# A two-norm sequence layer on eight cores: the second norm's last two pieces put behind the gating product, first loads cut into parts, and the first gate weights loaded in another place

## Chip, cores and metric

One Trainium2 chip, all 8 NeuronCores. Each core computes one of the 8 sequences of the batch, with no exchange between cores. The metric is the device time of the slowest core in microseconds.

## What is computed

For each sequence of T = 2048 steps with D = 1024 features:

```python
xz = einsum('btd,ed->bte', x, Win);  xi, z = split(xz, 2)              # N = 2048 each
lam = exp(-8 * softplus(omega) * sigmoid(einsum('bti,ji->btj', xi, Wl) + bl))
v   = einsum('bti,ji->btj', xi, Wv) + bv
h0  = xi[:, 0]
h_t = lam_t * (h_{t-1} - 2 v_t (v_t . h_{t-1}) / (v_t . v_t)) + (1 - lam_t) * xi_t
a   = einsum('bti,di->btd', silu(z) * h, Wout)
y   = layernorm(x + a)                                                   # the first norm
q   = clip(round(y / scale), -127, 127) * scale
out = layernorm(y + einsum('bsi,oi->bso', q, w_ternary - 1) + bias)      # the second norm
```

## The kernel before

The recurrence is solved by chunks: 16 chunks (`NCH`) of 128 steps (`L`). All instructions are put into one list for each engine, in the order of the Python code; an engine works through its list in order, and every instruction carries the semaphore waits that it needs. All DMAs stand in SyncE's list (SP). There are three stages.

**In-projection.** Output tiles `ec` 0 to 31 (128 columns of `Win` each) are made from 8 blocks `dc` of x, every f32 operand split into a high part (`XH`, `WH`, masked) and a low part (`XL`, `WL`, the rest), three products each: 4 matmuls of 512 columns for each product, `mm_in`. Tiles 0 and 1 run side by side while x arrives: `load_x(dc)` brings 1 MB into one of two buffers `XRAW`, `split_x` masks it on VectorE (`XMSK`), copies the high part on ScalarE and subtracts on VectorE. `load_x(dc + 2)` waits for the subtraction of block `dc`.

**Gates.** 64 tiles `n` (two halves of the sequence, 16 column tiles, two kinds: forget and value), each 16 blocks `ic` of 6 matmuls (`mm_gate`). Weights arrive in two buffers `GRAW` (`load_g`) and are split into `GB` on ScalarE (high) and VectorE (low) by `split_g`. The operand `XI`, 16 blocks of 512 KB, is read back from memory by `load_xi`. Between in-projection and gates the list reads: load of weight tile 0, sixteen `load_xi`, load of weight tile 1, the two splits, the last output of the in-projection (`evac_in(31)`), load of weight tile 2. A one-off clearing of the recurrence's state (`t_state`, a memset of `A`, L523) that waits for the end of the in-projection stands before these splits on VectorE.

**Chunks.** The last loop, `c` from 1 to 18, works on several chunks at once: `mm_out(c-1, ic)`, the out-projection of chunk c-1, is TensorE's main row of work, 16 blocks `ic` of 6 matmuls, and the rest is put between the blocks:

- after `ic` 2: `g1` of `gated(c)`, the gating product `Z = W * Z` on VectorE and its high part `GHL` on ScalarE; `gram(c+1)`, 32 f32 matmuls over `A` and `K` that wait for the state that `scan(c)` left in `A`; `chain_prep(c+1)` on VectorE (first instruction `SCG`);
- after `ic` 5 to 12: `chain_step` 0 to 7, a triangular solve by squarings, each step a few small matmuls, a copy on ScalarE and an addition on VectorE (`XT`); after each step one `job()`;
- after `ic` 13: all jobs that are left, then `gamma(c+1)` (a matmul over `UB`, the profile's `SCG`, and `XT`) and `scan(c+1)` on VectorE (`W` times the matmul's result, an addition, the scan L607, the copy of the state into `A`, L609), then `turn(c-2)`: 8 transposes of `QB` on TensorE and the copy `XNT` on ScalarE;
- after `ic` 15: `evac_out` (ScalarE, `R`) and `mm_ffn(c-2)`, 16 matmuls over `XNT` and `WFF`.

The jobs are 10 for each `c` where all parts exist: two halves of the low part `GHL` (`g2`, `g3`), four pieces of the first norm of chunk c-2 (the residual sum into `R`, statistics, `Y` and quantising, `QB`), and four of the second norm of chunk c-3: the scaled sum from PSUM into `OUT` (L721), the sum with `Y`, `stats` (two `bn_stats` L661 and L662, `bn_aggr` L663, an addition L664, a square root on ScalarE), and `last` (reciprocal L668, the scaling of `OUT` L669, the store). Eight of them go to the places after `ic` 5 to 12; `stats` and `last` fall to `ic` 13, ahead of `scan(c+1)`:

```python
            if ic >= 5:
                job()
            if ic == 13:
                while jobs:
                    job()
                if ahead:
                    gamma(c + 1)
                    scan(c + 1)
                if 0 <= c - 2 < NCH:
                    turn(c - 2)
```

The functions in question, with their line numbers:

Of the kernel before, what the change touches and what calls it, by code (L numbers as in the profile page):

```python
# [15 lines left out]
D = 1024  # L16
# [38 lines left out]
def build():  # L55
# [148 lines left out]
    t_wl = {}  # L204
    t_wmm = [None] * (2 * NIC)

    def load_x(dc):
        t_raw[dc] = dma(XRAW[dc % 2][:, :], d_xfm[dc * 128:(dc + 1) * 128, :], "lx%d" % (dc % 2),
                        (t_xl[dc - 2],) if dc > 1 else ())

    def split_x(dc):
        s = dc % 2
        prev = (t_xh[dc - 1], t_xl[dc - 1]) if dc else ()
        t_m = dve(lambda e: e.tensor_scalar(XMSK[:, :], XRAW[s].bitcast(I32)[:, :], -4096, None,
                                            AL.bitwise_and), (t_raw[dc],) + prev)
        msk = XMSK.bitcast(F32)[:, :]
        t_xh[dc] = act(XH[dc][:, :], msk, AF.Copy, (t_m,))
        t_xl[dc] = tt(XL[dc][:, :], XRAW[s][:, :], msk, AL.subtract, (t_m,))

    def load_w(ec):  # L220
        t_wraw[ec] = dma(WRAW[ec % 2][:, :], d_win[ec], "lw%d" % (ec % 2),
                         (t_wl[ec - 2],) if ec > 1 else (), eng="sync")

    def split_w(ec):
        s = ec % 2
        prev = (t_wh[ec - 1], t_wl[ec - 1]) if ec else ()
        done = t_wmm[ec - 2] if ec > 1 else None
        t_m = dve(lambda e: e.tensor_scalar(WMSK[:, :], WRAW[s].bitcast(I32)[:, :], -4096, None,
                                            AL.bitwise_and), (t_wraw[ec],) + prev)
        msk = WMSK.bitcast(F32)[:, :]  # L230
        t_wh[ec] = act(WH[s][:, :], msk, AF.Copy, (t_m, done))
        t_wl[ec] = tt(WL[s][:, :], WRAW[s][:, :], msk, AL.subtract, (t_m, done))

    def mm_in(ec, dc):
        s = ec % 2
        b0 = 4 * s
        first = tuple(free[b0:b0 + 4]) if dc == 0 else ()
        wh = WH[s][:, dc * 128:(dc + 1) * 128]
        wl = WL[s][:, dc * 128:(dc + 1) * 128]
        tok = None  # L240
        for i, (lhs, rhs, ws) in enumerate(((wh, XH, (t_wh[ec], t_xh[dc]) + first),
                                            (wh, XL, (t_xl[dc],)),
                                            (wl, XH, (t_wl[ec],)))):
            for qt in range(4):
                tok = pe(pb[b0 + qt][:, :], lhs, rhs[dc][:, qt * 512:(qt + 1) * 512],
                         dc == 0 and i == 0, dc == NDC - 1 and i == 2,
                         ws if qt == 0 else (), inc=(i == 2 and qt == 3))
        return tok

    t_xst = [None] * NIC  # L250
# [32 lines left out]
    def prep(job):  # L283
        s = job % 2
        if job < NIC:
            t_l = dma(ORAW[s][:, :], d_wo[job], "lo%d" % s, (t_ocv[s], t_xl[NDC - 1]))
# [12 lines left out]
    load_x(0)  # L299
    load_w(0)  # L300
    load_w(1)
    load_x(1)
    dma(COLS[:, :], d_cols[:, :], "lc")
    dma(SCL[:, :], d_sc[:, :], "lc")
    dma(IDE[:, :], c_id[:, :], "lc")
    t_con = dma(CSL2[:, :], c_sl2[:, :], "lc")
    split_w(0)
    split_x(0)
    split_w(1)
    for dc in range(NDC):  # L310
        if dc:
            split_x(dc)
# [11 lines left out]
    t_c = dve(lambda e: e.memset(ONE[:, :], 1.0))  # L324
# [195 lines left out]
    def load_wo(ic):  # L520
        t_wo[ic] = dma(WO[ic][:, :], d_wos[ic], "lwo%d" % ic, (t_ximm[ic], t_rec[ic]) + t_oall_cv)

    t_state = dve(lambda e: e.memset(STATE, 0.0), (t_in_pe, t_out[0], t_out[1]))  # L523
    t_xt = {}
    t_dvp = {}
    t_ub = {}
# [302 lines left out]
    for c in range(1, NCH + 3):  # L829
        ahead = c + 1 < NCH  # L830
        out = c - 1 < NCH
        if c == 2:
            old[1] = tuple(t_gst[1]) + (t_gfree[1],)
            t_bfn = dma(BFN[:, :], d_bf[:, :], "lbf", old[1])
        if c < NCH:
            g1, g2, g3 = gated(c)
            jobs[:0] = [g2, g3]
        if 0 <= c - 2 < NCH:
            jobs += first_norm(c - 2)
        if 0 <= c - 3 < NCH:  # L840
# [24 lines left out]
        if 0 <= c - 2 < NCH:  # L865
# [66 lines left out]
```

How the kernel before makes its waits and increments, by code:

```python
            def body(e):  # L873
                for fn, need, s, by in q.ops[eng]:
                    for n, v in need:
                        e.wait_ge(sems[n], v)
                    ins = fn(e)
                    if s is not None:
                        ins.then_inc(sems[s], by)
```

## Time and profile before

| | us |
|---|---|
| median of 3 runs (lowest, highest) | 2704.52 (2701.24, 2780.37) |
| the profiled execution, its own time | 2681.28 |
| its span on the slowest core (core 0) | 2679.8 |
| spans of the 8 cores | 2672.4 to 2679.8 |
| TensorE busy (share of the span) | 2570.6 (96%) |
| VectorE busy | 1239.9 (46%) |
| ScalarE busy | 621.9 (23%) |
| granted TensorE clock, mean of core 0 | 0.985 |

Times in the profile count from the span's start. PE is TensorE's matmul row, PEld its weight loads, DVE is VectorE, ACT is ScalarE, SP is SyncE. A granted clock of 1.00 is 2.4 GHz, 0.50 is 1.2 GHz. A row of a timeline gives start, duration, engine, line, operation, destination and sources, and in brackets how long the engine had been idle before it and what ended that.

### The profile page before, as it was taken

Reading aid. Unit: us, or ns where it says so; the run is one execution under the profiler, and the core shown is the slowest. Engines: PE = TensorE matmul, PEld = TensorE weight load, DVE = VectorE, ACT = ScalarE, POOL = GpSimd, SP = SyncE. Lnnn points to the kernel's source line nnn. Section 1 sums busy time; section 2 is a strip of 40 time slices with the busy share of each in tenths; the row PEclk is TensorE's granted clock in tenths of the full one; section 3 lists DMA queues with packets and bytes.
Section 4 is the critical chain, followed back from the end, with each engine's and each line's share of the span. In section 5 each row is a group of like instructions: output and inputs, shape, how many; then the busy total and the mean of one; then the engine's idle time right before and its main releaser. Section 6 shows DMA issues by size and latency. Waiting matters only on the chain.

```text
span 2679.8 us, 30518 instructions; the slowest of 8 cores (2672.4 to 2679.8 us)
## 1 busy us (share of the span) xinstructions
PE 2570.6 (96%) x12099; PEld 1518.7 (57%) x12272; DVE 1239.9 (46%) x1419; ACT 621.9 (23%) x749; POOL 0.2 (0%) x4
## 2 busy tenths in 40 slices
PE   7999999999999999999999999999999898999996
PEld 6888888888644444444444444444445555555552
DVE  6222221110054545445454454454545677777775
ACT  3111121111132332323323223233232111111110
POOL 0000000000000000000000000000000000000000
PEclk9999999999999999999999999999999899999998
DMA  5344445443655254353484554535439975556621
GB/s 180 90 122 125 123 115 128 107 110 83 185 145 132 84 138 111 102 142 89 123 227 111 141 166 109 138 81 135 114 84 270 313 241 183 179 197 212 205 102 40
DMA packets 255117, 380.68 MB, mean 142 GB/s; under 512 B 8704, under 2 KB 205568, under 8 KB 231424
## 3 DMA queue, kind: packets, MB, share of 16 engines
q1 hardware_dynamic: 254976, 378.73, 49.4%
q8 instruction: 98, 1.61, 0.2%
q14 instruction: 43, 0.35, 0.0%
HBM read 242.38 MB, written 136.31 MB: 141 GB/s over the span
## 4 chain that ended last, share of the span: by engine, by line
PE 84%; DVE 11%; issue 2%; DMA 1%; SPq 1%; ACT 1%; DVEq 0%; ACTq 0%
PE pb L174 84%; DVE W L195 2%; DVE W L607 2%; DVE STT L661 1%; SPq L192 1%; DVE OUT L195 1%; DVE STT L662 1%; DMA W<-ws 1%; DVE OUT L721 1%; DMA LS<-ss 0%; DVE Y L669 0%; DVE R L690 0%; DMA WRAW<-w_in 0%; DVE XT L195 0%; DVE STT L663 0%
## 5 line engine op out<-in xcount | busy, mean ns | idle before, releaser
L174 PE MATMUL pb<-XI,GB 128*128 128x512 bf16 x6018 | 1326.6, 380 | 12.5 <-DVE GB L195 3.8
L174 PEld LDWEIGHTS pb<-XI,GB 128*128 128x128 bf16 x6144 | 602.0, 98 | 729.9 <-issue 12.9
L174 PE MATMUL pb<-WO,GHL 128*128 128x512 bf16 x1489 | 347.2, 379 | 4.1 <-ACT R L189 1.3
L174 PE MATMUL pb<-XH,WH 128*128 128x512 f32 x1024 | 274.7, 390 | 16.7 <-ACT XH L189 15.1
L174 PE MATMUL pb<-XL,WH 128*128 128x512 f32 x1024 | 274.5, 390 | 0.0
L174 PE MATMUL pb<-XH,WL 128*128 128x512 f32 x1024 | 274.3, 390 | 0.0
L174 PEld LDWEIGHTS pb<-WO,GHL 128*128 128x128 bf16 x1536 | 149.8, 99 | 151.8 <-issue 1.8
L174 PEld LDWEIGHTS pb<-XH,WH 128*128 128x128 f32 x1024 | 192.5, 188 | 57.0 <-issue 17.1
L189 ACT ACT_TABLE_LOAD x67 | 86.0, 1283 | 573.3 <-PE pb L174 558.1
L174 PEld LDWEIGHTS pb<-XL,WH 128*128 128x128 f32 x1024 | 192.8, 188 | 40.2
L174 PEld LDWEIGHTS pb<-XH,WL 128*128 128x128 f32 x1024 | 192.8, 188 | 40.1
L195 DVE TENSOR_TENSOR GB<-GRAW,GB 128x2048 bf16<-128x2048 f32 x64 | 146.5, 2289 | 40.2 <-ACT GB L189 37.8
L442 DVE SCALAR_TENSOR_TENSOR GNC<-GLS,GNC 128x1024 f32<-128x1024 f32 x32 | 39.2, 1225 | 233.4 <-ACT GLS L189 231.7
L189 ACT ACTIVATE GB<-GRAW 128x2048 bf16<-128x2048 f32 x64 | 121.7, 1901 | 54.6 <-PE pb L174 28.9
L174 PE MATMUL pb<-A,K 128*128 128x129 f32 x512 | 81.2, 332 | 42.5 <-DVE A L609 42.5
L189 ACT ACTIVATE GV<-pb,COLS 128x512 f32<-128x512 f32 x64 | 40.5, 684 | 338.6 <-PE pb L174 338.6
L174 PEld LDWEIGHTS pb<-A,K 128*128 128x128 f32 x512 | 78.7, 246 | 49.4 <-issue 49.3
L195 DVE TENSOR_TENSOR GGE<-GV,GGE 128x1024 f32<-128x1024 f32 x32 | 39.2, 1225 | 144.7 <-ACT GV L189 144.7
L441 DVE MEMSET GLS<- 128x1 f32 x16 | 0.9, 59 | 225.9 <-ACT GLS L189 225.9
L195 DVE TENSOR_TENSOR XOUT<-pb,XOUT 128x512 bf16<-128x512 f32 x64 | 39.8, 684 | 120.1 <-ACT XOUT L189 120.0
L195 DVE TENSOR_TENSOR OOUT<-ORAW,OOUT 128x1024 bf16<-128x1024 f32 x16 | 19.6, 1226 | 160.5 <-ACT OOUT L189 160.5
L189 ACT ACTIVATE PP<-pb 128x256 f32<-128x256 f32 (+1 forms) x112 | 39.3, 351 | 206.2 <-PE pb L174 121.7
(91 smaller groups left out, 1656.8 us busy)
## 6 DMA issues: line engine op xcount, KB each, us to landing
GRAW<-w_l SPq DMA_DIRECT2D x32, 1024.0 KB, 12.3
GRAW<-w_v SPq DMA_DIRECT2D x32, 1024.0 KB, 11.6
WRAW<-w_in SPq DMA_DIRECT2D x32, 512.0 KB, 8.5
xis<-XOUT SPq DMA_DIRECT2D x16, 1024.0 KB, 6.3
zs<-ZOUT SPq DMA_DIRECT2D x16, 1024.0 KB, 7.7
XI<-xis SPq DMA_DIRECT2D x32, 512.0 KB, 12.4
ks<-GGE SPq DMA_DIRECT2D x32, 512.0 KB, 3.4
as_<-GRE SPq DMA_DIRECT2D x32, 512.0 KB, 4.3
```

Of the source, the lines that this page charges most:

```text
L174: return q.do("tensor", lambda e: e.matmul(out, lhsT, rhs, start=start, stop=stop), waits, inc)
L189: return q.do("scalar", lambda e: e.activation(out, src, func, **kw), waits)
L192: return q.do(eng, lambda e: e.dma_start(dst, src), waits, sem=sem, by=16)
L195: return dve(lambda e: e.tensor_tensor(out, a, b, op), waits)
L441: t_ls = dve(lambda e: e.memset(gls[:, 0:1], 0.0), (t_ls,))
L442: t_n = dve(lambda e: e.scalar_tensor_tensor(gnc[:, :], gls[:, :], -1.0, gnc[:, :], AL.add, AL.mult), (t_ls, t_x))
L607: t_use["S", c] = dve(lambda e: e.tensor_tensor_scan(W[:, :], LS[:, :], W[:, :], 0.0, AL.mult, AL.subtract), (t_e, t_ld["S", c]))
L661: dve(lambda e: e.bn_stats(st[:, 0:6], src[:, 0:512]), (tok(),))
L662: t = dve(lambda e: e.bn_stats(st[:, 6:12], src[:, 512:1024]))
L721: t = dve(lambda e, cs=cs, oh=oh: e.scalar_tensor_tensor(o[:, cs], pb[oh][:, :], SCL[:, :], BFN[:, cs], AL.mult, AL.add), (t_use["F", c], ...
```

## The change

Four things are changed.

1. In the chunk loop up to `keep` jobs stay in the list at `ic` 13: none for c < 3, two for c from 3 to 15 (these are the second norm's `stats` and `last`), four for c of 16 and more. What is left over is run in the next turn of the loop after `ic` 2, behind `g1` and ahead of `gram` and `chain_prep`; where there is no scan to come (c of 15 and more) it is run at the end of `ic` 13, behind `turn`. The order within the 10 jobs is the same.
2. The first loads: x block 0 in four parts, block 1 in two, each with its own semaphore; the two first weight tiles in a part of 128 columns (all that `dc` 0 needs) and the rest. `split_x` and `split_w` work part by part, and `mm_in` waits part by part, also for its four PSUM banks. `load_w(0)`'s small part is issued first. A copy on ScalarE that needs no load stands at the head of its list.
3. `split_g(0)` stands right behind `load_g(0)`; `load_g(1)` is issued behind block 10 of the sixteen `load_xi` and no longer behind block 15; `load_g(2)` is issued before, and `split_g(1)` behind, `evac_in(31)`.
4. The memset of the state stands in the gate loop at n = 40.

```diff
@@ first loads
+    def cut(dc):
+        n = {0: 4, 1: 2}.get(dc, 1)
+        return [slice(i * T // n, (i + 1) * T // n) for i in range(n)]
     def load_x(dc):
+        t_raw[dc] = [dma(XRAW[dc % 2][:, c], d_xfm[dc * 128:(dc + 1) * 128, c],
+                         "lx%d" % (dc % 2) + (str(i) if dc < 2 else ""),
+                         (t_xl[dc - 2][-1],) if dc > 1 else ())
+                     for i, c in enumerate(cut(dc))]
...
+    WCUT = (slice(0, 128), slice(128, D))
...
@@ mm_in
             for qt in range(4):
+                ws = (tw if qt == 0 else None, tx[qt * n // 4] if tx else None,
+                      free[b0 + qt] if dc == 0 else None)
...
@@ start of the program
+    t_one = dve(lambda e: e.memset(ONE[:, :], 1.0))
+    act(VVD[:, :], ONE[:, :], AF.Copy, (t_one,))
+    load_w(0, 0)
     load_x(0)
-    load_w(0)
-    load_w(1)
+    load_w(1, 0)
+    load_w(0, 1)
+    load_w(1, 1)
     load_x(1)
...
-    split_w(0)
+    split_w(0, 0)
     split_x(0)
-    split_w(1)
+    split_w(1, 0)
+    split_w(0, 1)
+    split_w(1, 1)
@@ before the gates
-    t_state = dve(lambda e: e.memset(STATE, 0.0), (t_in_pe, t_out[0], t_out[1]))
+    t_state = None
...
     load_g(0)
+    split_g(0)
     for ic in range(NIC):
         load_xi(0, ic)
-    load_g(1)
-    split_g(0)
+        if ic == 10:
+            load_g(1)
+    load_g(2)
+    evac_in(2 * NIC - 1)
     split_g(1)
-    evac_in(2 * NIC - 1)
-    load_g(2)
...
         if n == 40:
+            t_state = dve(lambda e: e.memset(STATE, 0.0), (t_in_pe, t_out[0], t_out[1]))
@@ chunk loop
+        rest = len(jobs)
         if c < NCH:
             g1, g2, g3 = gated(c)
-            jobs[:0] = [g2, g3]
+            new = [g2, g3]
...
-            jobs += first_norm(c - 2)
+            new += first_norm(c - 2)
...
-            jobs += second_norm(c - 3)
+            new += second_norm(c - 3)
+        if c == 1:
+            jobs, rest = new + jobs, 0
+        else:
+            jobs += new
+        fresh = len(jobs) - rest
+        keep = 0 if c < 3 else 2 if c < NCH else 4
...
                 if c < NCH:
                     g1()
+                while len(jobs) > fresh:
+                    job()
                 if ahead:
                     gram(c + 1)
                     chain_prep(c + 1)
...
-            if ic >= 5:
+            if ic >= 5 and len(jobs) > keep:
                 job()
             if ic == 13:
-                while jobs:
+                while len(jobs) > keep:
                     job()
                 if ahead:
                     gamma(c + 1)
                     scan(c + 1)
                 if 0 <= c - 2 < NCH:
                     turn(c - 2)
+                while jobs and not ahead:
+                    job()
```

## Rows read from the trace of the kernel before

**Rows 1.** Windows, scan to scan: range, length, busy by engine, PEclk, DMA share, GB/s.
```profile
2185.96:2223.54 37.58, 34.25 (x190) 21.44 (x192) 27.94 (x41) 6.56 (x13) 0.00 (x0) 0.95 0.58 196
...
2561.51:2599.05 37.54, 34.21 (x190) 21.39 (x192) 27.94 (x42) 6.56 (x13) 0.00 (x0) 0.95 0.37 140
```

**Rows 2.** Chain of waits, one piece of one period: start, us, what.
```profile
2440.41 0.69 DVE STT L661
```

**Rows 3.** Timeline of that period: start, us, engine, line, operation, tiles, idle before.
```profile
2416.20 5.36 PE L174 MATMUL pb<-A,K 128*128 128x129 f32 x32 [2.62 <-DVE A L609]
2416.22 2.29 DVE L195 TENSOR_TENSOR Z<-W,Z 128x2048 f32<-128x2048 f32 x1 [0.17 <-DVE A L609]
...
2421.78 0.29 DVE L195 TENSOR_TENSOR SCG<-pb,IDE 128x128 f32<-128x128 f32 x1 [3.27 <-PE pb L174]
...
2422.84 0.35 DVE L551 SCALAR_TENSOR_TENSOR PP<-pb,DVN,CSL 128x128 f32<-128x128 f32 x1
...
2439.67 0.38 PE L174 MATMUL pb<-XT,SCG 128*128 128x128 f32 x2
...
2443.62 3.61 PE L174 MATMUL pb<-WFF,XNT 128*128 128x512 bf16 x16 [0.53 <-ACT XNT L189]
2443.66 2.28 DVE L195 TENSOR_TENSOR W<-W,pb 128x2048 f32<-128x2048 f32 x1
```

**Rows 4.** A window of 1.5 us inside the gram of that period, columns as Rows 1.
```profile
2417.30:2418.80 1.50, 1.50 (x9) 1.50 (x9) 1.22 (x1) 0.19 (x1) 0.00 (x0) 0.50 0.44 93
```

**Rows 5.** TensorE's timeline of the period before the second norm's first chunk.
```profile
2143.84 0.38 PE L174 MATMUL pb<-XT,SCG 128*128 128x128 f32 x2
...
2154.47 3.81 PE L174 MATMUL pb<-A,K 128*128 128x129 f32 x32
...
2176.60 0.38 PE L174 MATMUL pb<-XT,SCG 128*128 128x128 f32 x2
```

**Rows 6.** Timeline behind the last scan, TensorE and one ScalarE row.
```profile
2617.95 0.61 PE L178 MATMUL pb<-IDB,QB 128*128 128x128 bf16 x8 [2.40 <-DVE QB L692]
...
2623.88 5.30 PE L174 MATMUL pb<-WFF,XNT 128*128 128x512 bf16 x16 [2.73 <-ACT XNT L189]
...
2659.04 1.01 PE L178 MATMUL pb<-IDB,QB 128*128 128x128 bf16 x8 [5.25 <-DVE QB L692]
...
2663.71 1.01 ACT L189 ACTIVATE XNT<-pb 128x1024 bf16<-128x1024 bf16 x1
...
2664.97 5.39 PE L174 MATMUL pb<-WFF,XNT 128*128 128x512 bf16 x16 [4.92 <-ACT XNT L189]
```

**Rows 7.** Timeline of the program's start.
```profile
9.77 0.69 DVE L228 TENSOR_SCALAR WMSK<-WRAW 128x1024 int32<-128x1024 int32 x1 [9.77 <-DMA WRAW<-w_in]
...
15.08 2.05 PE L174 MATMUL pb<-XH,WH 128*128 128x512 f32 x4 [15.08 <-ACT XH L189]
...
46.16 1.93 ACT L189 ACTIVATE XH<-XMSK 128x2048 fp32r<-128x2048 f32 x1 [4.60 <-DVE XMSK L214]
...
50.08 1.07 PE L174 MATMUL pb<-XH,WH 128*128 128x512 f32 x4
```

**Rows 8.** DMA issues of the whole span: tiles, count, KB each, median us to landing.
```profile
out<-OUT SPq DMA_DIRECT2D x16, 512.0 KB, 2.6
...
wfs<-OOUT SPq DMA_DIRECT2D x8, 256.0 KB, 2.0
```

**Rows 9.** Timeline of the first two gate tiles.
```profile
718.75 21.70 PE L174 MATMUL pb<-XI,GB 128*128 128x512 bf16 x91 [2.04 <-DVE GB L195]
...
740.56 1.91 ACT L189 ACTIVATE GB<-GRAW 128x2048 bf16<-128x2048 f32 x1 [28.95 <-PE pb L174]
...
767.73 1.26 ACT L189 ACTIVATE GV<-pb,COLS 128x512 f32<-128x512 f32 x2 [0.21 <-PE pb L174]
```

**Rows 10.** DMA issues from 722 to 724.5 us: the last three blocks of XI.
```profile
XI<-xis SPq DMA_DIRECT2D x3, 512.0 KB, 14.0
```

**Rows 11.** The page's costliest group: matmuls of all 64 gate tiles, count, busy us.
```profile
L174 PE MATMUL pb<-XI,GB 128*128 128x512 bf16 x6018 | 1326.6, 380 | 12.5 <-DVE GB L195 3.8
```

More of the change, by code:

```diff
@@ L205, in build @@
     t_wmm = [None] * (2 * NIC)
+    def cut(dc):
+        n = {0: 4, 1: 2}.get(dc, 1)
+        return [slice(i * T // n, (i + 1) * T // n) for i in range(n)]
     def load_x(dc):
-        t_raw[dc] = dma(XRAW[dc % 2][:, :], d_xfm[dc * 128:(dc + 1) * 128, :], "lx%d" % (dc % 2),
-                        (t_xl[dc - 2],) if dc > 1 else ())
+        t_raw[dc] = [dma(XRAW[dc % 2][:, c], d_xfm[dc * 128:(dc + 1) * 128, c],
+                         "lx%d" % (dc % 2) + (str(i) if dc < 2 else ""),
+                         (t_xl[dc - 2][-1],) if dc > 1 else ())
+                     for i, c in enumerate(cut(dc))]
@@ L211, in split_x @@
     def split_x(dc):
         s = dc % 2
[L213 to L222, printed above, removed]
@@ L224, in split_w @@
-    def split_w(ec):
+        prev = (t_xh[dc - 1][-1], t_xl[dc - 1][-1]) if dc else ()
+        t_xh[dc], t_xl[dc] = [], []
+        for c, t_r in zip(cut(dc), t_raw[dc]):
+            t_m = dve(lambda e, c=c: e.tensor_scalar(XMSK[:, c], XRAW[s].bitcast(I32)[:, c], -4096,
+                                                     None, AL.bitwise_and), (t_r,) + prev)
+            msk = XMSK.bitcast(F32)[:, c]
+            t_xh[dc].append(act(XH[dc][:, c], msk, AF.Copy, (t_m,)))
+            t_xl[dc].append(tt(XL[dc][:, c], XRAW[s][:, c], msk, AL.subtract, (t_m,)))
@@ L225, in split_w, with load_w @@
+    WCUT = (slice(0, 128), slice(128, D))
+    def load_w(ec, part=None):
+        if part is not None:
+            c = WCUT[part]
+            t_wraw[ec, part] = dma(WRAW[ec % 2][:, c], d_win[ec][:, c], "lw%d%d" % (ec % 2, part))
+        else:
+            t_wraw[ec, 0] = dma(WRAW[ec % 2][:, :], d_win[ec], "lw%d" % (ec % 2), (t_wl[ec - 2, 1],))
+    t_mask = ()
+    def split_w(ec, part=None):
+        nonlocal t_mask
         s = ec % 2
-        prev = (t_wh[ec - 1], t_wl[ec - 1]) if ec else ()
+        c = slice(0, D) if part is None else WCUT[part]
+        k = part or 0
@@ L227, in split_w @@
         done = t_wmm[ec - 2] if ec > 1 else None
[L228 to L232, printed above, removed]
+        t_m = dve(lambda e: e.tensor_scalar(WMSK[:, c], WRAW[s].bitcast(I32)[:, c], -4096, None,
+                                            AL.bitwise_and), (t_wraw[ec, k],) + t_mask)
@@ L234, in mm_in @@
+        msk = WMSK.bitcast(F32)[:, c]
+        t_wh[ec, k] = act(WH[s][:, c], msk, AF.Copy, (t_m, done))
+        t_wl[ec, k] = tt(WL[s][:, c], WRAW[s][:, c], msk, AL.subtract, (t_m, done))
+        t_mask = (t_wh[ec, k], t_wl[ec, k])
+        t_wh[ec, 1], t_wl[ec, 1] = t_mask
     def mm_in(ec, dc):
@@ L236, in mm_in @@
         b0 = 4 * s
-        first = tuple(free[b0:b0 + 4]) if dc == 0 else ()
+        k = 1 if dc else 0
         wh = WH[s][:, dc * 128:(dc + 1) * 128]
         wl = WL[s][:, dc * 128:(dc + 1) * 128]
+        n = len(t_xh[dc])
         tok = None
-        for i, (lhs, rhs, ws) in enumerate(((wh, XH, (t_wh[ec], t_xh[dc]) + first),
-                                            (wh, XL, (t_xl[dc],)),
-                                            (wl, XH, (t_wl[ec],)))):
+        for i, (lhs, rhs, tw, tx) in enumerate(((wh, XH, t_wh[ec, k], t_xh[dc]),
+                                                (wh, XL, None, t_xl[dc]),
+                                                (wl, XH, t_wl[ec, k], None))):
             for qt in range(4):
+                ws = (tw if qt == 0 else None, tx[qt * n // 4] if tx else None,
+                      free[b0 + qt] if dc == 0 else None)
                 tok = pe(pb[b0 + qt][:, :], lhs, rhs[dc][:, qt * 512:(qt + 1) * 512],
                          dc == 0 and i == 0, dc == NDC - 1 and i == 2,
-                         ws if qt == 0 else (), inc=(i == 2 and qt == 3))
+                         ws, inc=(i == 2 and qt == 3))
         return tok
@@ L285, in prep @@
         if job < NIC:
-            t_l = dma(ORAW[s][:, :], d_wo[job], "lo%d" % s, (t_ocv[s], t_xl[NDC - 1]))
+            t_l = dma(ORAW[s][:, :], d_wo[job], "lo%d" % s, (t_ocv[s], t_xl[NDC - 1][-1]))
             hi, lo = OOUT[s][:, 0:D], OOUT[s][:, D:2 * D]
@@ L323, in build @@
     t_wom = dve(lambda e: e.tensor_scalar_mul(WOMN[:, :], WOM2[:, :], -1.0), (t_e,))
-    t_c = dve(lambda e: e.memset(ONE[:, :], 1.0))
     t_c = dve(lambda e: e.tensor_copy(IDB[:, :], IDE[:, :]), (t_con,))
@@ L366, in load_xi @@
             if ic < 2:
-                ws = (t_xl[NDC - 1], t_xh[NDC - 1])
+                ws = (t_xl[NDC - 1][-1], t_xh[NDC - 1][-1])
             else:
@@ L734, in second_norm @@
         return first, second, stats, last
-    t_pat = dma(PAT[:, :], c_pat[:, :], "lp", (t_wh[2 * NIC - 1], t_wl[2 * NIC - 1]))
+    t_pat = dma(PAT[:, :], c_pat[:, :], "lp", (t_wh[2 * NIC - 1, 1], t_wl[2 * NIC - 1, 1]))
     load_g(0)
+    split_g(0)
     for ic in range(NIC):
         load_xi(0, ic)
-    load_g(1)
-    split_g(0)
+        if ic == 10:
+            load_g(1)
+    load_g(2)
+    evac_in(2 * NIC - 1)
     split_g(1)
-    evac_in(2 * NIC - 1)
-    load_g(2)
     toks = []
@@ L834, in build @@
             t_bfn = dma(BFN[:, :], d_bf[:, :], "lbf", old[1])
+        rest = len(jobs)
         if c < NCH:
             g1, g2, g3 = gated(c)
-            jobs[:0] = [g2, g3]
+            new = [g2, g3]
+        else:
+            new = []
         if 0 <= c - 2 < NCH:
-            jobs += first_norm(c - 2)
+            new += first_norm(c - 2)
         if 0 <= c - 3 < NCH:
-            jobs += second_norm(c - 3)
+            new += second_norm(c - 3)
+        if c == 1:
+            jobs, rest = new + jobs, 0
+        else:
+            jobs += new
+        fresh = len(jobs) - rest
+        keep = 0 if c < 3 else 2 if c < NCH else 4
         for ic in range(NIC):
```

## The prediction

> **What bounds the kernel now.** I read the spans and clocks of the cores first (all eight within 0.3%, so one core speaks for all), then the busy time of each engine by stage, then the chain of waits, then timelines where the chain leaves TensorE. The in-projection and the gates are TensorE's own time at full clock, apart from their first microseconds. The chunk stage is not. It repeats every 37.55 us, eleven times from scan to scan, with TensorE busy 34.2 us and a granted clock of 0.95 [rows 1]. The chain passes there through the second norm's statistics on VectorE [rows 2]: they start at 2440.41, and `W` times gamma's result, the first step of the next scan, starts only at 2443.66, although the matmul that it needs was issued at 2439.67 and takes 0.38 [rows 3]. So the scan, the state and with it the next `gram` are 3.25 us later than the solve requires. TensorE shows it as 2.62 us of idleness before `gram` and 0.53 before the feed-forward matmuls, whose operand `XNT` stands behind the same norm's square root in ScalarE's order [rows 3]. After the longer gap the clock stands at 0.50, the 1.2 GHz level [rows 4], and `gram` takes 5.36 us; in the one period where no second norm stood before the scan it took 3.81, and that period, gamma to gamma, lasted 32.76 us [rows 5].
>
> **The chunk loop.** `stats` and `last`, 3.25 us of VectorE, go behind `g1`, where VectorE now waits 3.27 us for `gram` [rows 3]. No instruction is added. What the move does:
>
> - The scan starts at 2440.41 of this period, where VectorE ends the sum into `OUT`.
> - VectorE's loop: today `gram` follows the start of `W` times gamma by 37.54 - (2443.66 - 2416.20) = 10.08 us. From `gram` to the new start of the scan are 24.21, less 5.36 - 3.81 = 1.55 at full clock. Sum 24.21 - 1.55 + 10.08 = 32.74.
> - TensorE's loop: the period of rows 5, which had the solve, the first norm and the matmuls complete, 32.76.
> - Both agree, so almost no gap is left for the clock to fall in. I take 32.85, 4.70 less than today, and 11 x 4.70 = **51.7**. Bounds: only the two gaps go and `gram` stays slow, 11 x 3.15 = 34.7; the full 32.74 is reached, 52.9.
>
> The cover of the moved pair: the gating product starts with `gram` and takes 2.29, the pair ends 2.35 + 3.25 = 5.6 after `gram`'s start, whereas a full-clock `gram` is over after 4.0. So `chain_prep`, queued behind the pair on VectorE, is 1.6 late. Its result `PP` comes 1.41 after its start (2422.84 + 0.35 - 2421.78), at 7.0, and the first solve step stands on TensorE behind three blocks of `mm_out`, 18 matmuls of 3.61 / 16 = 0.226 (rows 3), at 8.0. That leaves 1.0; without this cover the 1.6 would be paid in each period (a rival). ScalarE: the square root now stands behind `GHL`'s copy, and the next copy behind it belongs to that first step, so it has the same cover. SP: the store of `OUT` stands ahead of the loads of `K` and `A` and holds them 1.6 us; they have most of a period to land. The two loads queued after the scan move with it. DMA share rises from 0.58 to about 0.66 with the shorter period.
>
> **Behind the last scan.** Three waits of TensorE stand there [rows 6]. The 0.53 before the feed-forward goes as above. The 2.40 before `turn` waits for `QB`: its work starts 3.25 earlier with the scan, and loses 1.1 of that to the held pair (3.25 less the some 2.1 in which VectorE waits for `GHL`, a copy of the shape that takes 1.91 in rows 9), while TensorE is 0.53 earlier; 2.40 - 2.15 + 0.53 = 0.8 stays. The 2.73 waits for `XNT` behind the second norm's square root; with the norm behind `turn` it goes, and 5.30 becomes 3.61 at full clock. Sum 0.53 + 1.6 + 2.73 + 1.69 = **6.5**. For the last chunk `XNT` starts at 2663.71, though its transposes end at 2660.05: **3.6**. In both places the norm itself still ends before the next work that needs VectorE. Bounds: 5 and 11 for the two together.
>
> **The start.** TensorE starts at 15.08, after the mask of the first weights had waited for its load until 9.77 [rows 7]. With 64 KB of weights and a quarter of x in front it can start near 7. That gain isn't kept: in the sixth block the high part is ready at 48.09 and used at 50.08, so only 2.0 us of slack lie between TensorE and the chain of loads, each of which waits until a buffer is split. How much earlier these loads run the trace doesn't show. From above: the 8 us of the earlier start. From below: four loads become ten; 512 KB land in 2.6 us and 256 KB in 2.0 [rows 8], so some 1.4 us of each don't depend on size; if six such parts came one after the other, 8.4 us, less the slack, would be lost: -6.4. The slack plus some 3 us by which the first split buffer comes free earlier gives **5.0**, and I stay there, since the first four loads were in flight together and all but the last had arrived when TensorE started. The Trainium skill, "DMA: Bandwidth & Descriptors", section "Bandwidth", says to batch transfers to 1 MiB or more, and in its anatomy of one DMA it gives a fixed 2.0 us for each; six of these in a row would turn my 5.0 into a loss of some 10 us, 2647 in all. No row here shows them in a row.
>
> **Into the gates.** TensorE begins tile 0 near 716, waits 2.04 us for the low part (VectorE had been held by the memset), and the second tile ends at 767.5 [rows 9]. A tile at full clock is 1326.6 / 64 = 20.73 [rows 11], so two would end at 757.5: 10.0 are lost to gaps and to low clock after them. Not all returns. The weights of tile 1 land at 740.5 [rows 9], 2.5 us behind the last `XI`, which lands near 738 [rows 10]. Put in front of five blocks they make the last block land at 740.5, and tile 0, which would otherwise be through at 736.7, ends one block (1.3) later, at 741.8. Tile 1, without a wait, ends at 762.5: **5.0**. Bounds: 2.8, if the five blocks come 1 us later still and a gap before block 11 brings low clock; 10.0, if memory delivers faster. The memset later and the early copy on ScalarE cost below 0.1 in places where those engines idle.
>
> **Sum.** 51.7 + 6.5 + 3.6 + 5.0 + 5.0 = 71.8. Against the profiled execution's 2681.28 this is 2609.5. The timed runs stand 23.2 above it (2704.52), and I carry that over: **2632** (2632.7).
>
> **Rivals.**
>
> - *`gram` stays slow.* A gap just long enough remains in each period. Then 34.7 instead of 51.7: 2650. For it: the two loops balance to 0.02 us, so any delay opens a gap. Against it: 3.81 in rows 5. Chance 0.12.
> - *The held pair delays the solve.* VectorE becomes the bound; 1.6 x 11 = 17.6: 2650. Against it: 1.0 us of cover is left. Chance 0.08.
> - *The two transitions give nothing*, as the x loads' chain and the `XI` loads set their own pace: 2643. Chance 0.11.
> - *The cut loads come one after the other* (the page's rule): -6.4 instead of 5.0, 2644. Against it, the overlap of the first loads. Chance 0.05.
> - *Slower than before: the low clock lasts beyond `gram`.* Place: the blocks between `gram` and gamma, some 20 us at full clock. Price: each microsecond of that work run at 1.2 GHz takes one more. It decides once more than 6.5 us of it per period are affected (the 4.7 and a share of 20.1 / 11 from the rest). With 10 us the period is 42.85, 11 x 5.3 = 58 lost, 20 won elsewhere: 2743. For it: a gap of 2.62 had brought the fall. Against it: the gaps get shorter, and after them full clock was back within `gram` or soon after. Chance 0.04.
> - That the pair isn't moved at all is excluded by counting: from c = 3 ten jobs face eight places and two stay.
>
> **Chances and range.** The forecast, 2618 to 2642, has 0.60. 2% is 54 us, about what a measurement of this kernel can tell from no change: below 2650.4 is faster. The first two rivals lie on that line, half of their 0.20 beyond it: 0.60 + 0.11 + 0.05 + 0.10 = 0.86. I take 0.04 off since the 23.2 between the runs and the profile is carried over untested: 0.82 faster, 0.14 within, 0.04 slower. Range 2614 to 2651: above it takes in all cases but the slow one; below, the upper bounds together (52.9 + 11 + 8 + 10 = 82, 2623) and some 9 us by which that 23.2 might shrink.
>
> **What would show it.** Right: the scan's first product directly behind the sum into `OUT`; no idle time before `gram` or the feed-forward beyond 0.3 us; `gram` at 3.8; 32.7 to 33.1 from scan to scan at a granted clock near 1.00; `chain_prep` after the held scaling; the last feed-forward some 3.6 closer to its transposes; TensorE's start near 7 and a wait before block 11 of the first gate tile. Wrong: a solve step that waits for `PP`, a clock of 0.50 anywhere between two scans, idle time before the blocks of x at the start as long as what was won.

## The result and the profile after

The changed kernel takes **2612.23 us** (median of 4 runs, 2611.26 to 2685.19). The longest, in which the cores of one die (cores 0 to 3, or 4 to 7) were granted a lower clock, and runs like it of all kernels below, are left out of what follows: 2611.26 to 2612.31 remain. The kernel before took 2702.88 in that comparison, a ratio of **0.9666 [0.9647, 0.9685]**. The profiled executions stand 69.1 apart, 2681.28 and 2612.16, where the sum of the prediction had 71.8. The forecast of 2632 was 20 us too high, and 2612.23 lies just below its range of 2614 to 2651: the sum held, and the 23.2 us that were put on top of it did not.

The changed kernel's page, first section (busy us, share of the span, instructions; the slowest core):

```profile
span 2610.4 us, 30745 instructions; the slowest of 8 cores (2603.0 to 2610.4 us)
PE 2562.2 (98%) x12272; PEld 1504.5 (58%) x12272; DVE 1239.4 (47%) x1431; ACT 625.1 (24%) x756; POOL 0.2 (0%) x4
```

Means over the eight cores of the two profiled executions, between marks read from the timelines, and what the prediction had for the same stretch (by these marks 3.25 of its tail belong to the row above, since the scan itself moves 3.25 towards gamma):

| stretch, us | before | after | change | predicted |
|---|---|---|---|---|
| to the first gate matmul | 715.45 | 713.13 | -2.3 | -5.0 |
| from there to the first out-projection matmul | 1351.05 | 1347.33 | -3.7 | -5.0 |
| from there to the fourth scan | 79.91 | 80.08 | +0.2 | 0 |
| fourth to last scan, 12 periods | 449.89 | 391.42 | -58.5 | -51.7 - 3.25 |
| last scan to the end | 80.72 | 74.22 | -6.5 | -10.1 + 3.25 |
| span | 2677.02 | 2606.19 | -70.8 | -71.8 |

**One period.** Windows of the changed kernel, columns as in [rows 1]: from one turn to the next, and 1.5 us inside `gram`, for [rows 4]:

```profile
2171.82:2204.37 32.55, 32.55 (x194) 19.92 (x192) 27.76 (x42) 6.68 (x13) 0.00 (x0) 1.00 0.69 227
2182.80:2184.30 1.50, 1.50 (x16) 1.50 (x15) 1.50 (x1) 0.00 (x0) 0.00 (x0) 1.00 0.56 82
```

Here TensorE is busy for all of the 32.55 at full clock, 1.00 in both windows; in [rows 1] it was 34.2 of 37.55 at 0.95. The chain of waits (start, us, what), which went through VectorE's statistics in [rows 2], stays on TensorE:

```profile
2164.97 6.84 PE pb L174 x39
2171.82 0.45 PE pb L178 x8
2172.26 17.64 PE pb L174 x98
```

The timeline shows why:

```profile
2170.86 1.22 DVE L195 TENSOR_TENSOR OUT<-OUT,Y 128x1024 f32<-128x1024 f32 x1
2171.43 0.39 PE L174 MATMUL pb<-XT,SCG 128*128 128x128 f32 x2
2172.00 2.28 DVE L195 TENSOR_TENSOR W<-W,pb 128x2048 f32<-128x2048 f32 x1
2174.69 3.62 PE L174 MATMUL pb<-WFF,XNT 128*128 128x512 bf16 x16
2177.21 4.42 DVE L636 TENSOR_TENSOR_SCAN W<-LS,W 128x2048 f32<-128x2048 f32 x1 [0.17 <-DVE W L195]
2182.04 3.65 PEld L174 LDWEIGHTS pb<-A,K 128*128 128x128 f32 x32 [0.34 <-issue]
2182.07 3.81 PE L174 MATMUL pb<-A,K 128*128 128x129 f32 x32
2184.30 0.69 DVE L690 BATCH_NORM_STATS2 STT<-OUT 128x6 f32<-128x512 f32 x1
2186.86 0.81 DVE L698 TENSOR_SCALAR OUT<-OUT,STT 128x1024 f32<-128x1024 f32 x1
2187.58 0.28 DVE L195 TENSOR_TENSOR SCG<-pb,IDE 128x128 f32<-128x128 f32 x1
2188.63 0.35 DVE L580 SCALAR_TENSOR_TENSOR PP<-pb,DVN,CSL 128x128 f32<-128x128 f32 x1
2189.74 0.27 PE L178 MATMUL pb<-IDE,PP 128*128 128x128 f32 x1
```

Against [rows 3]: `W` times gamma's result follows the sum into `OUT` at once and starts 0.57 after gamma's matmul (3.99 before); `gram` and the feed-forward have no idle time of PE ahead of them (2.62 and 0.53 before); `gram` takes 3.81 in place of 5.36, as in [rows 5], and does so in all eleven periods; the statistics and the scaling of `OUT` stand behind `Z`, and `chain_prep`'s `SCG` behind those. `PP` ends at 2188.98, 0.76 before the first solve step wants it. The scans:

```profile
L636 DVE TENSOR_TENSOR_SCAN W<-LS,W x16: 4424/4425/4425, 2032.9 to 2536.1; 128x2048 f32<-128x2048 f32 x16
```

From the fifth scan (2177.21, above) to the last (2536.1) are 358.9, 11 x 32.63; [rows 1] gave 11 x 37.55. That is 54.2 won.

**Behind the last scan**, TensorE and one ScalarE row, for [rows 6]:

```profile
2556.01 0.61 PE L178 MATMUL pb<-IDB,QB 128*128 128x128 bf16 x8 [0.69 <-DVE QB L721]
2559.04 3.62 PE L174 MATMUL pb<-WFF,XNT 128*128 128x512 bf16 x16
2592.87 1.01 PE L178 MATMUL pb<-IDB,QB 128*128 128x128 bf16 x8 [5.60 <-DVE QB L721]
2593.98 1.02 ACT L189 ACTIVATE XNT<-pb 128x1024 bf16<-128x1024 bf16 x1 [4.97 <-PE pb L178]
2595.26 5.68 PE L174 MATMUL pb<-WFF,XNT 128*128 128x512 bf16 x16 [1.38 <-ACT XNT L189]
```

The 2.40 before `turn` is 0.69 (0.8 foretold), the 2.73 is gone, and the last feed-forward follows its transposes with 1.38 of idleness in place of 4.92.

**The start**, for [rows 7], and **the gates**, for [rows 9]:

```profile
8.36 0.77 PE L174 MATMUL pb<-XH,WH 128*128 128x512 f32 x1 [8.36 <-ACT XH L189]
20.10 0.70 PE L174 MATMUL pb<-XH,WH 128*128 128x512 f32 x2 [1.15 <-ACT XH L189]
22.03 0.86 PE L174 MATMUL pb<-XH,WH 128*128 128x512 f32 x2 [1.23 <-ACT XH L189]
```

```profile
715.42 14.66 PE L174 MATMUL pb<-XI,GB 128*128 128x512 bf16 x66
733.82 36.48 PE L174 MATMUL pb<-XI,GB 128*128 128x512 bf16 x156 [3.74 <-DMA XI<-xis]
763.92 1.27 ACT L189 ACTIVATE GV<-pb,COLS 128x512 f32<-128x512 f32 x2 [8.56 <-PE pb L174]
```

TensorE starts 6.7 sooner (7.1 in the mean of the cores) and waits again for the second block of x. Behind that wait it is slower too: from 20 to 26 us its mean clock on this core is 0.72, where the kernel before has 1.00.

```profile
20.00:26.00 6.00, 4.67 (x13) 3.44 (x14) 5.37 (x5) 2.97 (x2) 0.00 (x0) 0.72 0.53 194
```

The parts were in flight together, issued from 1.5 to 5.5 us and landed from 7.0 to 19.3: in the DMA issues of the first 30 us (tiles, count, KB each, median us to landing) a quarter took as long as a whole block later, and the halves behind the quarters more than twice that ([rows 8] have 2.0 for 256 KB, but for stores, and in another stage).

```profile
XRAW<-x_fm SPq DMA_DIRECT2D x3, 1024.0 KB, 6.0
XRAW<-x_fm SPq DMA_DIRECT2D x4, 256.0 KB, 6.1
XRAW<-x_fm SPq DMA_DIRECT2D x2, 512.0 KB, 13.5
```

The wait before block 11 of the first gate tile is there as foretold, and longer; a window of four us behind it shows the clock at 0.60, and the second tile ends at 763.9, not at 762.5. The last three blocks of `XI` take 15.6 to land (14.0 in [rows 10]). The group of [rows 11] has 3.8 of idleness ahead of it. The 12.5 of [rows 11] can't be set beside that: on core 0 of the kernel before, 126 of the 6144 matmuls are not on record, and 6.2 of its 12.5 lie behind 800 us, where the six cores with complete records show no idleness at all. On core 7, where all are on record in both kernels, 6.6 became 3.8 (below, the window behind the wait, then core 7 before and after):

```profile
736.00:740.00 4.00, 4.00 (x13) 1.46 (x12) 0.78 (x1) 0.00 (x0) 0.00 (x0) 0.60 1.03 357
```

```profile
L174 PE MATMUL pb<-XI,GB 128*128 128x512 bf16 x6144 | 1331.5, 379 | 6.6 <-DVE GB L195 3.4 <-ACT GB L189 3.1
L174 PE MATMUL pb<-XI,GB 128*128 128x512 bf16 x6144 | 1332.4, 380 | 3.8 <-DMA XI<-xis 3.7
```

### The profile page after: what moved, and what is told of

Same layout as the page of the kernel before. It is cut to its first block, busy times and chain, and to the rows that moved or that the text cites. A ratio compares the mean times of both kernels' runs of the same rounds, so it can differ in the third digit from the quotient of the medians.

```text
span 2610.4 us, 30745 instructions; the slowest of 8 cores (2603.0 to 2610.4 us)
## 1 busy us (share of the span) xinstructions
PE 2562.2 (98%) x12272; PEld 1504.5 (58%) x12272; DVE 1239.4 (47%) x1431; ACT 625.1 (24%) x756; POOL 0.2 (0%) x4
## 4 chain that ended last, share of the span: by engine, by line
PE 93%; DVE 3%; DMA 1%; SPq 1%; issue 1%; ACT 0%; DVEq 0%; ACTq 0%
PE pb L174 93%; SPq L192 1%; DVE W L195 1%; DVE W L636 1%; DMA XI<-xis 1%; DMA XRAW<-x_fm 1%; PE pb L178 0%; DVE STT L690 0%; DVE STT L691 0%; DVE OUT L750 0%; DVE Y L698 0%; DVE OUT L195 0%; DVE R L719 0%; DVE XT L195 0%; DVE R L195 0%
## 5 line engine op out<-in xcount | busy, mean ns | idle before, releaser
L174 PE MATMUL pb<-WO,GHL 128*128 128x512 bf16 x1536 | 356.5, 379 | 1.3 <-ACT R L189 1.3
L174 PE MATMUL pb<-XH,WH 128*128 128x512 f32 x1024 | 277.0, 391 | 12.9 <-ACT XH L189 12.5
L195 DVE TENSOR_TENSOR WL<-WRAW,WMSK 128x1024 fp32r<-128x1024 f32 (+2 forms) x34 | 39.5, 1163 | 120.5 <-PE pb L174 117.1
L189 ACT ACTIVATE ZOUT<-pb 128x512 f32<-128x512 f32 x64 | 33.1, 604 | 235.3 <-PE pb L174 235.3
## 6 DMA issues: line engine op xcount, KB each, us to landing
XI<-xis SPq DMA_DIRECT2D x32, 512.0 KB, 11.3
```

The costliest lines, as they stand in the source:

```text
L174: return q.do("tensor", lambda e: e.matmul(out, lhsT, rhs, start=start, stop=stop), waits, inc)
L189: return q.do("scalar", lambda e: e.activation(out, src, func, **kw), waits)
L195: return dve(lambda e: e.tensor_tensor(out, a, b, op), waits)
```

## Experiments

Two questions were put to the chip: where do the 20 us between sum and time lie, and are the terms of the sum what the prediction said.

**The chunk part alone** (the kernel before with part 1 of the change; the diff is the chunk loop's, above).

> The kernel before with the change of the chunk loop alone (the pair stats and last held behind the gating product), start and gates as before. Both theories: the profiled execution is 64 us shorter than the 2681.3 of before (54 in the periods, 10 behind the last scan), about 2617. Theory A (the some 20 us by which the timed runs of the kernel before stand above its profiled execution are TensorE at 1.2 GHz after the gap before gram, for longer than in the profiled execution): with the gap the 20 us go as well, timed 2617 to 2620, ratio 0.968. Theory B (the 20 us belong to the launch, the start or the gates and have nothing to do with the gap): timed 2637, ratio 0.976.

Measured: 2614.88, 2615.61 and 2616.89, a ratio of 0.9755 [0.9737, 0.9772]; a period has 32.55 us of which TensorE is busy for 32.54:

```profile
2177.00:2209.55 32.55, 32.54 (x192) 19.80 (x190) 27.76 (x42) 6.68 (x13) 0.00 (x0) 1.00 0.69 226
```

The kernel before took 2679.5 to 2682.8 in nine runs on this chip, its profiled time without the 20 us, and 2691.16 in a tenth, in which cores 6 and 7 were granted 0.975 and 0.977. So part 1 is worth some 66, and all else 2 to 5. The time is close to theory A's and the ratio is theory B's: between the two this run can't decide, since the 20 us that they are about are not there.

**The first loads alone** (part 2 on the kernel before).

> The kernel before with the cut first loads alone. Profiled execution 1 to 4 us shorter than before, since the first matmul comes 7 us earlier but the second block of x lands 3 to 4 us later. Theory A: the gap before gram is still there, so the timed runs stay some 20 us above the profiled one, about 2700, ratio 0.999. Theory B with the start as the place: timed and profiled agree near 2679, ratio 0.991. The forecast's own size for this part was 5.0 us.

Measured: a ratio of 0.9995 [0.9976, 1.0014]; four runs between 2675.9 and 2680.2, and one of 2689.17 with cores 6 and 7 at 0.976 and 0.977. By the ratio nothing can be told from zero, and its interval reaches from 6 us won to 4 lost. The spans of single cores say more: over all runs, the dies whose four cores were all granted 0.984 or more have a mean span of 2674.4 (64 spans), and those of the kernel before 2677.2 (88 spans). That is 2.8.

**The gates' order alone** (parts 3 and 4 on the kernel before).

> The kernel before with the gates' part alone (weight tile 1 loaded behind block 10, the memset moved, the order of the splits). Profiled execution 4 to 5 us shorter than before. Theory A: timed runs still some 20 us above that, about 2698, ratio 0.998. Theory B with the gates as the place: timed and profiled agree near 2677, ratio 0.990.

No ratio came of it. In the profiled run (2691.54) cores 4 to 7 had a clock of 0.977; the other four had spans of 2674.5 to 2677.1, 2675.5 in the mean against 2677.0 in the kernel before, and 1348.8 from the first gate matmul to the first out-projection matmul against 1351.05. So some 2 us. Over all its executions, counted as for the first loads alone, the mean span is 2674.7 (20 spans) for 2677.2.

The profile also shows what such a lower mean clock is made of. Cores 4 to 7 have it in one stretch of the chunk loop, from about 2125 to 2285 us, and there it is 0.81 throughout, not only behind a gap; `gram` has 0.5 of idleness ahead of it there in place of 2.6. In the profiled run of the first loads alone, itself a long one (2781.28), cores 6 and 7 have 0.81 from 20 to 700 us, in the in-projection, where TensorE hardly waits, while cores 4 and 5 of the same die have 1.00 there. The two windows (core 4 of this run, core 6 of that one):

```profile
2160.00:2200.00 40.00, 39.20 (x190) 22.80 (x192) 28.17 (x41) 6.68 (x13) 0.00 (x0) 0.81 0.48 167
```

```profile
20.00:700.00 680.00, 678.49 (x2581) 562.95 (x2581) 137.60 (x161) 114.12 (x162) 0.00 (x0) 0.81 0.32 102
```

So this is another lowering than the fall to 0.50 behind the gap ahead of `gram`, and it needs no gap.

**The gap ahead of `gram` filled** (on the kernel before).

```diff
+                if ahead and c >= 3:
+                    for i in range(10):
+                        pe(pb[5][:, :], GHL[(c - 1) % 2][:, 0:128], WO[0][:, 0:512], True, True)
                 if ahead:
                     gram(c + 1)
```

> The kernel before with ten matmuls of 512 columns more in each chunk from 3 to 14, on TensorE ahead of gram, over operands that are in place and into a PSUM bank that nothing reads: 2.16 of the 2.62 us of the gap are filled, nothing else is changed and the scan is as late as before. Theory A: the clock no longer falls, gram takes 3.8 instead of 5.4, each period is 1.5 us shorter; profiled execution 2664, timed also about 2664 (ratio 0.986), so extra work makes the kernel 38 us faster in the timed runs. Theory B: profiled 2664, timed 2685 (ratio 0.993). If the gap's length alone mattered and not the clock: 2681 and 2702, ratio 1.000.

Measured: 2664.57 in one run, the profiled one, 17 less than the kernel before, with more work. (The mean span of the dies with every core at 0.984 or more, 20 spans from all its runs, is 2660.3 for 2677.2, also 17.) A window of one period, and `gram` in the timeline:

```profile
2332.00:2368.00 36.00, 35.01 (x203) 20.82 (x202) 27.95 (x42) 6.56 (x13) 0.00 (x0) 1.00 0.59 205
```

```profile
2336.85 3.81 PE L174 MATMUL pb<-A,K 128*128 128x129 f32 x32 [0.46 <-DVE A L609]
```

The window is core 0's, the row core 4's. The state arrives no sooner, but the gap is 0.46 instead of 2.62, `gram` is back at 3.81, and the period is 35.99: the low clock alone had cost 37.55 - 35.99 = 1.56 of each period, the 1.55 of the prediction. Theory A has this clock last longer in some executions of the kernel before. No run shows that: the lowered clock that was caught in profiles is the 0.81 above, and the kernel before had no such 20 us on this chip.

**The changed kernel again, on a second chip.**

> The changed kernel once more, beside the kernel before on the same chip. In the first comparison the kernel before took 2702.9 us while its profiled execution took 2681.3; on the chip of the first experiments it took 2679.5 to 2682.8. If the 20 us between the two belong to the chip or hour of that first comparison (first theory), the changed kernel comes out at 2610 to 2615 here and the kernel before at 2679 to 2683, a ratio of 0.974. If they belong to the kernel before (rival: a lower clock behind the gap ahead of gram, present in some executions only), the kernel before is found again near 2700 in part of its executions and the ratio falls towards 0.967.

Measured: 2611.48, 2612.57, 2613.7, 2614.52, and the kernel before 2681.41 to 2682.61 in nine runs: **0.9743 [0.9729, 0.9756]**. The first theory holds. What the other value was, a later comparison on this same chip showed. There seven runs of the kernel before were at 2678.97 to 2682.42 or at 2702.71 and 2704.06, and the spans and granted clocks of the eight cores were, in the two:

```
2702.71  spans 2701.2 2699.6 2677.6 2675.9 2675.4 2674.6 2677.9 2675.2   clocks 0.976 0.975 0.986 0.986 0.986 0.986 0.986 0.986
2704.06  spans 2700.6 2702.5 2680.6 2675.4 2674.6 2670.7 2676.9 2680.8   clocks 0.974 0.974 0.986 0.986 0.987 0.988 0.986 0.985
```

Two cores of eight were granted less, and took some 24 us longer than the rest. The same befell variants of the changed kernel: the one with the first loads undone (2612.59 and 2612.91, but 2632.71 with cores 6 and 7 at 0.984 and 0.982, 2634.64 with cores 0 and 1 at 0.983), and the one with two late products below. So it isn't a property of the kernel before.

**VectorE later by 1.2 and by 2.4** (on the changed kernel; `range(2)`, chained, in the second).

```diff
                 if ahead:
+                    if c >= 3:
+                        for _ in range(1):
+                            tt(PAT[:, :], PAT[:, :], PAT[:, :], AL.mult)
                     gamma(c + 1)
                     scan(c + 1)
```

> The changed kernel, with one product of PAT with itself (128x1024, some 1.2 us of VectorE) put ahead of gamma and the scan in each chunk turn from c = 3 on, whose result is not used. If TensorE has no slack (the two loops balance), the scan and with it gram come 1.2 later. Theory one, the gap ahead of gram is all that is lost and the clock stays full: a period of 33.75 instead of 32.55, 11 x 1.2 = 13 more, 2625. Theory two, a gap of 1.2 already brings the low clock into gram: 1.55 on top, a period of 35.3, 30 more, 2642. If there was slack: less than 13.

> As the run with one late product, with two of them, one behind the other: 2.4 us ahead of the scan. Theory one (full clock): a period of 35.0, 11 x 2.4 = 27 more, 2639. Theory two (low clock behind the gap): 36.5, 43 more, 2655. In the kernel before a gap of 2.62 ahead of gram went with a clock of 0.50 in gram, so theory two is the likelier here; the two runs together tell between which gaps the fall lies.

Measured: 2624.67 to 2626.66 (0.979 [0.9772, 0.9808]) and 2648.6 and 2650.5, with a third run of 2670.23 in which cores 0 and 1 had 0.98 (0.9904 [0.9872, 0.9937], that run included). A window from gamma to gamma and `gram` with one product late:

```profile
2169.99:2203.68 33.69, 32.69 (x193) 19.89 (x192) 28.91 (x43) 6.67 (x13) 0.00 (x0) 1.00 0.67 216
```

```profile
2181.76 3.81 PE L174 MATMUL pb<-A,K 128*128 128x129 f32 x32 [1.00 <-DVE A L638]
```

and with two late, two periods that follow each other:

```profile
2170.11:2205.13 35.02, 32.68 (x193) 19.91 (x192) 30.14 (x44) 6.67 (x13) 0.00 (x0) 1.00 0.62 211
2205.13:2241.78 36.65, 34.32 (x193) 21.53 (x192) 30.22 (x44) 6.67 (x13) 0.00 (x0) 0.95 0.61 202
```

```profile
2183.21 3.81 PE L174 MATMUL pb<-A,K 128*128 128x129 f32 x32 [2.34 <-DVE A L638]
2218.22 5.45 PE L174 MATMUL pb<-A,K 128*128 128x129 f32 x32 [2.33 <-DVE A L638]
```

One product of 1.22 costs 1.13 in each period: VectorE's loop had 0.09 of slack, and "the two loops agree" is shown. Theory one holds at a gap of 1.00, where `gram` stays at full clock. At 2.34 both theories are half right: periods of 35.01 and of 36.65 take turns, with the same gap and the clock falling in every second `gram` only.

**`chain_prep` later by 1.2** (on the changed kernel).

```diff
+                if ahead and c >= 3:
+                    tt(PAT[:, :], PAT[:, :], PAT[:, :], AL.mult)
                 if ahead:
                     gram(c + 1)
                     chain_prep(c + 1)
```

> The changed kernel with the same product of PAT with itself (1.2 us of VectorE), this time behind the moved pair and ahead of chain_prep. By the trace of the changed kernel PP is complete some 0.75 us before TensorE comes to the first solve step; the prediction had 1.0 of cover. With that cover 0.3 to 0.5 per period would show as a wait of the first solve step, 11 x 0.4 = 4 to 5 us, 2617. If there is no cover, the whole 1.2 is paid, 13 us, 2626; if the solve has more slack than the trace shows, nothing, 2613.

Measured: 2617.84 and 2618.74, a period of 33.10 (the window from gamma to gamma), and the first solve step waits:

```profile
2204.00:2237.10 33.10, 32.74 (x193) 19.84 (x191) 28.90 (x43) 6.68 (x13) 0.00 (x0) 1.00 0.67 223
```

```profile
2220.15 1.22 DVE L195 TENSOR_TENSOR PAT<-PAT 128x1024 f32<-128x1024 f32 x1
2222.82 0.30 PE L178 MATMUL pb<-IDE,PP 128*128 128x128 f32 x1 [0.36 <-DVE DVP L582]
```

Of 1.22 the period pays 0.55, so 0.67 were covered. The held pair's cover exists, and is a third smaller than the 1.0 foretold.

**The gates' order undone, the first loads undone** (each on the changed kernel).

> The changed kernel with the part before the gates put back (weights of gate tile 1 behind all sixteen blocks of XI, memset before the splits). The prediction gave this part 5.0 us, so this kernel would take 2617 to 2619 beside the 2612 to 2614 of the changed kernel; the two traces show 3.7 between first gate matmul and first out-projection matmul as the mean of the cores, so 2616 to 2617. If the wait before block 11 has eaten all of it, 2612 to 2614.

> The changed kernel with the first loads put back in one piece each. The prediction gave the start 5.0 us: 2617 to 2619. By the traces the first gate matmul came 2.3 us sooner as the mean of the cores and 0.5 on the slowest: 2613 to 2616. If the cut loads lose behind what they win in front (the run with this part alone gave a ratio of 0.9995), 2612 to 2614 or less.

Measured: 2612.2 to 2614.0 in four runs, and 2612.59 and 2612.91 in two, where the changed kernel had 2611.48 to 2614.52: neither can be told from nothing in the time (the ratios, 0.972 [0.967, 0.9769] and 0.9757 [0.9693, 0.9822], are wide because runs of the kind shown above are in them). In the means of the cores the stretches were, against 713.23 and 1348.36 in the changed kernel's own run on this chip: gates undone 712.94 and 1349.94; loads undone 715.47 and 1348.35. So the loads are worth 2.2 ahead of the first gate matmul and the order 1.6 behind it. Of that the mean span of the cores keeps 1.3 and 0.5 (2609.42 and 2608.62 for 2608.12). With the gates' order undone TensorE waits 2.04, 2.93 and 0.53 in the first two tiles on core 0; over the cores on which all 6144 matmuls are on record its idleness ahead of gate matmuls is 5.5 in the mean, and 4.2 with the order of the change.

**The blocks of `XI` first** (on the changed kernel; `store` is the store of output tile 30, the last but one of the in-projection).

```diff
+            if ec == 2 * NIC - 2:
+                held.append(store)
+            else:
+                store()
...
-    t_pat = dma(PAT[:, :], c_pat[:, :], "lp", ...)
     load_g(0)
     split_g(0)
     for ic in range(NIC):
         load_xi(0, ic)
         if ic == 10:
             load_g(1)
     load_g(2)
+    held.pop()()
+    t_pat = dma(PAT[:, :], c_pat[:, :], "lp", ...)
     evac_in(2 * NIC - 1)
```

> The changed kernel, with the store of the last output tile but one of the in-projection and the load of PAT held until behind the load of gate tile 2, so that they no longer stand in front of the sixteen loads of XI. If the wait of 3.74 us before block 11 of the first gate tile and the low clock behind it (0.55 to 0.60 from 732 to 740) come from the place of these blocks in the list, the blocks land some 5 us earlier, that wait goes and 4 to 7 us are won, 2606 to 2609. If memory delivers at its own pace there (rival), the blocks land as before and the time stays within 1 us.

Measured: **2604.58 to 2605.66**, 0.9714 [0.97, 0.9727], where the changed kernel had 0.9743 beside the same runs of the kernel before. The first 277 gate matmuls on record, close to three tiles, run without a pause, and the window over the first two tiles has full clock:

```profile
715.33 59.96 PE L174 MATMUL pb<-XI,GB 128*128 128x512 bf16 x277
```

```profile
715.33:757.50 42.17, 42.17 (x197) 19.17 (x197) 16.03 (x14) 15.20 (x15) 0.00 (x0) 1.00 0.75 227
```

The last block of `XI` lands at 727.6 in place of 739.7. The place in SP's list decided, not memory's pace: here 9.4 of the 10.0 of the prediction's upper bound are had (1341.67 between the two marks of the table, mean of the cores, for 1351.05), and on the six cores with all gate matmuls on record no idleness is left ahead of them.

**The start cut differently** (on the kernel with `XI` first: x block 0 in two parts, block 1 whole, the loads of four small constants behind the loop over the blocks of x).

```diff
-        n = {0: 4, 1: 2}.get(dc, 1)
+        n = {0: 2}.get(dc, 1)
```

> The kernel with XI first (2605.5), with x block 0 in two parts in place of four, block 1 whole, and the four small constant loads put behind the loop over the x blocks. If what the blocks of x lose behind the start comes from the number of loads in front of them, they land sooner, and 1 to 2 us are won: 2603 to 2605. If the four parts are what lets TensorE start near 8, and the loads behind are held by the buffers alone, TensorE starts later and nothing is won or 1 to 2 are lost.

Measured: **2602.66 to 2603.88**, the fastest of all kernels here, 2 us below the one that it changes. TensorE starts at 9.38 and waits once for the second block:

```profile
9.38 1.19 PE L174 MATMUL pb<-XH,WH 128*128 128x512 f32 x2 [9.38 <-ACT XH L189]
11.64 1.19 PE L174 MATMUL pb<-XH,WH 128*128 128x512 f32 x2 [1.07 <-ACT XH L189]
20.68 1.31 PE L174 MATMUL pb<-XH,WH 128*128 128x512 f32 x4 [2.32 <-ACT XH L189]
```

The first gate matmul comes at 712.73 in the mean of the cores and at 714.7 on the last (712.89 and 715.3 with four parts): the two parts start TensorE 1.4 later in the mean of the cores and lose nothing by it, since the second block of x lands 1.9 sooner (16.3 for 18.2). Where the 2 us come from is not shown: the mean span of the cores in the two profiles differs by 0.6 (2599.72 for 2600.33).

## Why the prediction was right, and where it failed

- **The step that failed** is the last of the sum: "The timed runs stand 23.2 above it (2704.52), and I carry that over". The sum itself, 2609.5, is within 3 us of the 2612 measured. The 23 us belonged to the executions, not to the kernel: in two later comparisons the kernel before took what its profile shows, 2679.5 to 2682.8 in eighteen of nineteen runs, and where it took 2691 in one and 2702 to 2704 in a third comparison, two cores were granted a lower clock. That this was so in the first comparison too is the likeliest reading, but stays open: the spans and clocks of the cores in those runs are not on record. Two profiles show the lowered clock as a stretch at 0.81; what brings it on is not shown. The prediction's text had the hint: "all eight within 0.3%" and a range of runs in which none came near 2681. The profile was the best measurement of the kernel. The range let the 23.2 shrink by 9 at most, and should have reached to the sum without it.
- **The chunk loop**: right, and larger: 54.2 over the 11 periods for 51.7. The rate is TensorE's busy time, 32.55, a little below both loops' estimates (32.74 and 32.76); the mechanism (state late, gap, low clock in `gram`) is shown by filling the gap (1.56 of low clock) and by the late product (1.13 of 1.22).
- **Rivals in the loop**: `gram` doesn't stay slow, and the held pair doesn't delay the solve, with 0.7 of cover to spare where the prediction had 1.0. The slow rival has nothing for it: the clock is 1.00 throughout the period.
- **Behind the last scan**: 6.5 by the scans' marks, 9.7 from gamma, for 10.1.
- **The start**: 5.0 was too much. 2.3 arrive at the first gate matmul, 1.3 to 2.8 in the mean spans (loads undone, loads alone), and nothing that can be told in the time. As idle time the 5.0 did come: up to 700 us TensorE is idle 11.3 in place of 16.4, in the mean of the cores, since of the 7.1 by which it starts sooner 2.0 come back as waits for the parts of block 0 and for block 1 (1.15 and 1.23 on the slowest core). The term that the prediction put at nothing is TensorE's own time, which grows by 2.7: on the slowest core the clock behind the wait is 0.72. Other cores (core 1) show no such fall behind it, and how the 2.7 divide is not shown. The loss of the rival with the cut loads is not seen: with the cut loads alone the ratio is 0.9995. By the Trainium skill ("DMA: Bandwidth & Descriptors", section "Bandwidth"), which wants transfers of 1 MiB or more, a loss was to be expected. The trace agrees in that the second block, in halves behind the quarters, lands at 18.2 in place of 14.6 (means of the cores), and not in the sum. The fixed 2.0 us of the prediction's estimate stand in that page of the Trainium skill, in its anatomy of one DMA, for DMAs issued from GpSimd, while these are issued by SyncE.
- **Into the gates**: 5.0 foretold, 3.7 by the first pair of profiles, some 2 by the order alone, 1.6 by undoing it. The wait before block 11 was foretold, but not its size, 3.74; the low clock behind it stood in the lower bound of 2.8 only, and that is nearer to what came.
- The two misses on the transitions (some 4 to 6 us too much) and the chunk loop (some 3 too little) nearly cancel: that the sum comes within 3 us is in part luck.

## What to carry to other kernels

When the timed runs and the profiled execution of the same program differ by more than their spread, find out which cores make the difference, and at which granted clock, before adding it to a forecast; a sum made on the profile speaks for an execution like the profiled one. In a loop whose state goes round through two engines, look for work that stands between solve and state but belongs to neither, and move it to where the engine waits anyway: a gap removed there is worth half as much again when the clock had fallen behind it (3.15 and 1.56 here). Ahead of a change of stage, put first in the queue what the next stage waits for; it was worth some 8 us here, where an earlier start was worth at most 3.

## What the hardware showed beyond that

More work made a kernel faster: ten matmuls whose result is not used, 10 x 0.226 = 2.3 us of TensorE in each period, brought the clock in `gram` from 0.50 to 1.00 and 17 us in all. And the fall of the clock isn't a function of the gap alone: with 2.34 us of idleness ahead of each `gram` it fell in every second one, from the sixth scan to the last, on all eight cores; with 2.62 it fell in each, with 1.00 in none. The threshold, if there is one, is not shown. A second lowering, to 0.81, lasted 160 us on four cores in one profile and 680 us on two in another; it came with a gap and without one, and the 160 us cost those cores some 12 us.
